# Prologue with one modulation transfer, tokens ahead of the folding weights, one-column modulation products and a late RMS factor

## The diff under test

The two transfers of `wmod_a` become one, and `small` moves to the queue of ScalarE. All tokens are loaded ahead of `kab` and `wqn`. The modulation columns sa and ca come from products with a one-column moving operand (`columns`) and are read from PSUM, where a broadcast row was multiplied with the identity and summed. `cq` is turned before its RMS factor is known; the factor is applied where the query products are read. Folding, turning and products change their order on TensorE, and `a_1`, `a_2` are taken in halves.

```diff
@@ -210,12 +209,13 @@
         block = ctx.enter_context(nc.Block())
 
 
-        CA_BANK, SA_BANK, MEAN_BANK, BIAS_BANK, CQ_BANK, CQT_BANK = 7, 5, 0, 1, 2, 7
-        XP_BANKS = (2, 7)
+        CA_BANK, SA_BANK, MEAN_BANK, BIAS_BANK, CQ_BANK, CQT_BANK = 5, 6, 0, 1, 2, 7
+        XP_BANKS = (3, 4, 6, 2)
+        ROT_BANKS = (2, 7)
         A1_BANK, A2_BANK = 3, 5
         WARM_BANK, REST_BANK = 6, 3
         MODB_BANK = 2
-        V2_BANKS, GA_BANK, GB_BANK = (4, 5, 5, 5), 2, 0
+        V2_BANKS, GA_BANK, GB_BANK = (4, 5, 5, 5), 4, 0
         ACC_BANK, OUT_BANK = 4, 5
         H2_BANKS, LG_BANK = (1, 6), 7
         QT_BANKS = (7, 3)
...
@@ -259,21 +259,24 @@
         def _(sp):
             HALF = NT // 2 * HID
             QCOL = NT * HID
-            sp.dma_start(small[:], small_d).then_inc(ld["small"], 16)
-            sp.dma_start(wmod_a[:, :, HID:], wmod_a_d[:, :, HID:]).then_inc(ld["mod_ca"], 16)
-            sp.dma_start(wmod_a[:, :, 0:HID], wmod_a_d[:, :, 0:HID]).then_inc(ld["mod_sa"], 16)
+            sp.dma_start(wmod_a[:], wmod_a_d).then_inc(ld["mod_a"], 16)
             sp.dma_start(w_in[:], w_in_d).then_inc(ld["win"], 16)
             sp.dma_start(x_tok[:, QCOL:], xk_d[:, QCOL:]).then_inc(ld["xk_q"], 16)
-            sp.dma_start(kab[:], kab_d).then_inc(ld["kab"], 16)
             for g in range(2):
+                cols = slice(g * HALF, (g + 1) * HALF)
+                sp.dma_start(x_tok[:, cols], xk_d[:, cols]).then_inc(ld[f"xk{g}"], 16)
+
+            def folding_weights(g):
                 cols = slice(g * 8 * QL, (g + 1) * 8 * QL)
                 sp.dma_start(wqn[:, cols], wqn_d[:, cols]).then_inc(ld[f"wqn{g}"], 16)
-                cols = slice(g * HALF, (g + 1) * HALF)
-                sp.dma_start(x_tok[:, cols], xk_d[:, cols]).then_inc(ld[f"xk{g}"], 16)
-            sp.dma_start(rope_s[:], rope_d).then_inc(ld["rope"], 16)
+
+            sp.dma_start(kab[:], kab_d).then_inc(ld["kab"], 16)
+            folding_weights(0)
             sp.dma_start(wqp1[:], wqp1_d).then_inc(ld["wqp"], 16)
             for g in range(2):
                 sp.dma_start(wqp2[QL2 * g:QL2 * (g + 1), :], wqp2_d[:, g * BANK:(g + 1) * BANK]).then_inc(ld["wqp"], 16)
+            sp.dma_start(rope_s[:], rope_d).then_inc(ld["rope"], 16)
+            folding_weights(1)
             sp.dma_start(mask_s[:], mask_d).then_inc(ld["mask"], 16)
             sp.dma_start(wmod_b[:], wmod_b_d).then_inc(ld["mod_b"], 16)
             sp.dma_start(oab[:], oab_d).then_inc(ld["oab"], 16)
...
@@ -296,56 +299,64 @@
 
         @block.scalar
         def _(act):
+            act.dma_start(small[:], small_d).then_inc(ld["small"], 16)
             act.dma_start(ident_s[:], ident_d).then_inc(ld["ident"], 16)
+
+            act.wait_ge(set_done, 1)
+            act.activation(table_s[:], warm_mat[:, 0:1], ACT.Silu).then_inc(table_done, 1)
+            act.wait_ge(ld["small"], 16)
+            act.activation(csil[:], c_s, ACT.Silu).then_inc(csil_done, 1)
             for g in range(2):
                 act.dma_start(qln2[QL2 * g:QL2 * (g + 1), :], small_d[0:QL2, C_QLN:C_QLN + 2]).then_inc(ld["qln2"], 16)
-            act.wait_ge(ld["small"], 16)
-            act.activation(csil[:], c_s, ACT.Silu).then_inc(csil_done, 1)
             act.wait_ge(ld["ident"], 16)
             act.activation(ident_b[:], ident, ACT.Copy).then_inc(round_done, 1)
 
+            act.wait_ge(table_done, 1)
             act.activation(table_s[:], ident[:, 0:1], ACT.Exp).then_inc(table_done, 1)
 
             def take_a1(g):
-                act.wait_ge(a_mm, 2)
-                act.activation(a_1[:, g * BANK:(g + 1) * BANK], ps[:, A1_BANK + g, :], ACT.Copy).then_inc(a1_done, 1)
+                act.wait_ge(a_mm, g + 1)
+                act.activation(a_1[:].rearrange("p (b c) -> p b c", b=2)[:, :, g * P * 2:(g + 1) * P * 2],
+                               ps[:, A1_BANK:A1_BANK + 2, g * P * 2:(g + 1) * P * 2], ACT.Copy).then_inc(a1_done, 1)
 
             def take_turned(j):
                 act.wait_ge(xp_mm, j + 1)
-                act.activation(x_t[:, 2 * j * HID:2 * (j + 1) * HID], ps[:, XP_BANKS[j % 2], :], ACT.Copy).then_inc(xp_done, 1)
+                act.activation(x_t[:, 2 * j * HID:2 * (j + 1) * HID], ps[:, XP_BANKS[j], :], ACT.Copy).then_inc(xp_done, 1)
 
             act.wait_ge(xq_mm, 1)
             act.activation(x_t[:, NT * HID:], ps[:, CQT_BANK, 0:HID], ACT.Copy).then_inc(xq_done, 1)
             act.wait_ge(bias_mm, 1)
             act.activation(b_row[:], ps[:, BIAS_BANK, 0:CIN], ACT.Copy).then_inc(brow_done, 1)
-
-            act.wait_ge(cq_done, 1)
-            act.activation(sq_q, cq[:], ACT.Square, accum_out=ssq[:, SQ:SQ + 1]).then_inc(sq_done, 1)
+            take_turned(0)
+            take_turned(1)
 
             act.wait_ge(qs_done, 2)
             act.wait_ge(cqt_mm, 1)
             act.activation(cq_t1[:], ps[:, CQT_BANK, 0:P], ACT.Copy, scale=q_s[:, 0:1]).then_inc(cqt_done, 1)
             act.activation(cq_t2[:], ps[:, CQT_BANK, P:2 * P], ACT.Copy, scale=q_s[:, 1:2]).then_inc(cqt_done, 1)
+            act.wait_ge(cq_done, 2)
+            act.activation(sq_q, cq[:, 0:QL], ACT.Square, accum_out=ssq[:, SQ:SQ + 1]).then_inc(sq_done, 1)
 
             def key_squares(g):
                 for t in range(4 * g, 4 * g + 4):
                     act.wait_ge(ck_done, t + 1)
                     act.activation(sq_k[:, t], ck[:, t, ROPE:CKV], ACT.Square, accum_out=ssq[:, t:t + 1]).then_inc(sq_done, 1)
 
-            take_turned(0)
-            take_turned(1)
-            take_a1(0)
-            take_a1(1)
             take_turned(2)
             take_turned(3)
+            take_a1(0)
             key_squares(0)
+            act.wait_ge(ld["mask"], 16)
+            act.activation(mask_b[:], mask_s[:], ACT.Copy).then_inc(round_done, 1)
             key_squares(1)
+            take_a1(1)
 
             def absorbed(g):
                 act.wait_ge(qp_mm, 3 + g)
                 act.wait_ge(sq_done, NT + 1)
-                act.activation(q_pairs[:, :, g, ROPE:DH],
-                               ps[:, A2_BANK + g, :].rearrange("p (n c) -> p n c", c=KVL), ACT.Copy).then_inc(qabs_done, 1)
+                act.wait_ge(rms_done, 1)
+                act.activation(q_pairs[:, :, g, ROPE:DH], ps[:, A2_BANK + g, :].rearrange("p (n c) -> p n c", c=KVL), ACT.Copy,
+                               scale=rms[:, SQ:SQ + 1]).then_inc(qabs_done, 1)
 
             def take_queries(j):
                 act.wait_ge(qt_mm, j + 1)
...
@@ -495,28 +504,17 @@
             dve.memset(euler[:], math.e).then_inc(set_done, 1)
             dve.memset(k_tok[:, :, DH:DH + 1], 1.0).then_inc(set_done, 1)
 
-            dve.wait_ge(csil_done, 1)
-            dve.tensor_copy(csb[:], csil[:].unsqueeze(2).to_broadcast([P, KH, P])).then_inc(csb_done, 1)
-
-            def mod_columns(bank, first, n):
-                dve.wait_ge(mod_mm, n)
-                row = ps[:, bank, 0:KH * P].rearrange("p (k j) -> p k j", k=KH)
-                dve.tensor_tensor(diag[:], row, ident.unsqueeze(1).to_broadcast([P, KH, P]), ALU.mult).then_inc(diag_done, 1)
-                dve.wait_ge(diag_done, n)
-                dve.tensor_reduce(mod_a[:, first:first + KH], diag[:], AX.X, ALU.add).then_inc(mod_done, 1)
-                dve.wait_ge(mod_done, n)
-
-
-            dve.wait_ge(ld["ident"], 16)
-            mod_columns(CA_BANK, KH, 1)
-            dve.tensor_scalar(ca_b[:], mod_a[:, KH:2 * KH].unsqueeze(2).to_broadcast([P, KH, P]), 1.0, 1.0 / HID, ALU.add,
+            dve.wait_ge(mod_mm, 1)
+            dve.tensor_scalar(ca_b[:], ps[:, CA_BANK, KH:2 * KH].unsqueeze(2).to_broadcast([P, KH, P]), 1.0, 1.0 / HID, ALU.add,
                               ALU.mult).then_inc(cab_done, 1)
-            mod_columns(SA_BANK, 0, 2)
-            dve.tensor_copy(sa_b[:], mod_a[:, 0:2].unsqueeze(2).to_broadcast([P, KH, P])).then_inc(sab_done, 1)
-
-            def take_a2():
-                dve.wait_ge(a_mm, 2)
-                dve.tensor_copy(a_2[:], ps[:, A2_BANK, :]).then_inc(a2_done, 1)
+            dve.tensor_scalar(mod_a[:, KH:2 * KH], ps[:, CA_BANK, KH:2 * KH], 1.0, None, ALU.add).then_inc(mod_done, 1)
+            dve.wait_ge(mod_mm, 2)
+            dve.tensor_copy(sa_b[:], ps[:, SA_BANK, 0:KH].unsqueeze(2).to_broadcast([P, KH, P])).then_inc(sab_done, 1)
+
+            def take_a2(g):
+                dve.wait_ge(a_mm, g + 1)
+                cols = slice(g * 2 * P, (g + 1) * 2 * P)
+                dve.tensor_copy(a_2[:, cols], ps[:, A2_BANK, cols]).then_inc(a2_done, 1)
 
             def statistics(tiles, before):
                 for t in tiles:
...
@@ -528,16 +526,16 @@
                 part = slice(tiles[0], tiles[-1] + 1)
                 dve.tensor_scalar(var_e[:, part], mv[:, part, 1], LN_EPS, None, ALU.add).then_inc(ln_var, 1)
 
-            dve.tensor_scalar(mod_a[:, KH:2 * KH], mod_a[:, KH:2 * KH], 1.0, None, ALU.add).then_inc(mod_done, 1)
             dve.wait_ge(ld["xk_q"], 16)
             statistics([SQ], 0)
 
```

(128 more changed lines are left out.)

## The computation

```python
mod = (silu(c) @ wmod).reshape(1, 6, 1, 256)          # sa, ca, ga, sb, cb, gb
h = layernorm(x) * (1 + ca) + sa                      # x: 1 x 1024 x 256
q = rmsnorm(h @ wq_a.T, q_a_ln_w) @ wq_b.T            # 192 latents, 16 heads of 128 + 64
q_nope, q_pe = split(q)
ckv = h @ wkv_a.T                                     # 64 latents and 64 rotary columns
kv, k_pe = rmsnorm(ckv[..., :64], kv_a_ln_w), ckv[..., 64:]
q_pe, k_pe = rope(q_pe), rope(k_pe)
q_abs = einsum('bhsd,hdc->bhsc', q_nope, q_absorb)
scores = (q_abs . kv + q_pe . k_pe) * SCALE, causal
att = softmax(scores) . kv, then out_absorb and wo
x = x + bounded(ga) * att
h = layernorm(x) * (1 + cb) + sb
x = x + bounded(gb) * moe(h)                          # 8 experts, top 2, silu gate
```

## Where the time went without the edit

| what | value |
|---|---|
| time, median of 2 runs | 114.72 us (114.1 to 115.34) |
| the profiled execution's own time | 115.39 us |
| its span, slowest core | 113.6 us |
| PE, DVE, ACT, POOL busy | 91%, 65%, 56%, 54% |
| query tokens issued | 3.33 us |
| first modulation product | 5.43 us |
| diagonal products and sums on DVE | 6.65 to 9.45 us |
| wo issued | 12.10 us |
| first turned queries | 33.33 us |

### One profiled run, no edit

One profiled execution on the slowest core, in us unless ns is written; L12 is line 12 of the kernel. 1 busy time (PEld: TensorE's weight loads), 2 busy tenths in 40 slices (PEclk: granted clock), 3 DMA queues, 4 the chain that ended last, 5 costly groups with the idle time before them and its releaser, 6 DMA issues.

```text
span 113.6 us, 2408 instructions; the slowest of 8 cores (111.3 to 113.6 us)
## 1 busy us (share of the span) xinstructions
PE 102.8 (91%) x874; PEld 85.0 (75%) x874; DVE 74.3 (65%) x213; ACT 63.3 (56%) x156; POOL 60.9 (54%) x54
## 2 busy tenths in 40 slices
PE   6963868979999999989999999999999699999990
PEld 6933467964278968776899899988898587788990
DVE  0146435677888799998869978686635678424471
ACT  1901116285079569695996969678687311235430
POOL 0000113039773089992592074949698897994420
PEclk9999999999989999999999999999999959999999
DMA  1889999999989999992000000000000000000001
GB/s 34 193 210 319 282 312 333 290 345 400 332 275 351 351 320 336 331 339 84 11 0 6 0 0 6 0 0 3 0 6 0 3 0 0 0 0 6 3 0 46
DMA packets 4332, 15.69 MB, mean 138 GB/s; under 512 B 736, under 2 KB 1760, under 8 KB 4064
## 3 DMA queue, kind: packets, MB, share of 16 engines
q1 hardware_dynamic: 4016, 15.47, 42.2%
q10 hardware_dynamic: 304, 0.07, 0.3%
HBM read 15.40 MB, written 0.13 MB: 137 GB/s over the span
## 4 chain that ended last, share of the span: by engine, by line
PE 59%; DVE 13%; DMA 9%; POOL 8%; issue 3%; SPq 3%; ACT 2%; DVEq 0%; ACTq 0%; POOLq 0%
PE ps L1257 11%; DMA wqn<-in_wqn 9%; POOL lo L877 6%; PE ps L1279 5%; PE ps L1081 5%; PE ps L1159 4%; PE ps L988 3%; PE ps L1101 3%; PE ps L994 3%; PE ps L1153 3%; PE ps L944 3%; PE ps L1121 3%; PE ps L1054 2%; DVE neg_sel L643 2%; PE ps L1131 2%
## 5 line engine op out<-in xcount | busy, mean ns | idle before, releaser
L877 POOL TENSOR_TENSOR lo_first<-w_first,w_hi 128x1536 fp32r<-128x1536 f32 x4 | 13.8, 3456 | 10.2 <-ACT w_hi L411 10.2
L799 POOL TENSOR_TENSOR rstd<-var_e,half_neg 128x4 f32<-128x4 f32 (+1 forms) x3 | 2.6, 867 | 18.7 <-DVE var_e L529 18.7
L391 ACT ACTIVATE probs<-ps,neg_use 128x128 f32<-128x128 f32 x32 | 8.9, 360 | 1.0 <-DVE neg_use L648 1.0
L773 DVE TENSOR_TENSOR act_lo<-ps,act_hi 128x256 fp32r<-128x256 f32 x8 | 3.4, 425 | 7.3 <-ACT act_hi L479 7.0
L479 ACT ACTIVATE act_hi<-ps 128x256 fp32r<-128x256 f32 x8 | 3.1, 386 | 8.7 <-PE ps L1266 8.6
L1153 PEld LDWEIGHTS ps<-v_either,probs_t 128*128 128x128 f32 x48 | 6.4, 190 | 1.3 <-issue 0.8
L1159 PE MATMUL ps<-k_tok,probs_t 128*64 128x65 f32 x192 | 7.4, 226 | 0.0
L401 ACT ACTIVATE probs_t<-ps 128x512 f32<-128x512 f32 x8 | 4.8, 606 | 4.1 <-PE ps L1121 4.1
L1159 PEld LDWEIGHTS ps<-k_tok,probs_t 128*64 128x64 f32 x192 | 6.2, 137 | 1.0
L1153 PE MATMUL ps<-v_either,probs_t 128*128 128x130 f32 x48 | 6.8, 278 | 0.1
L1081 PE MATMUL ps<-k_t,q_e 128*128 128x128 f32 x48 | 6.7, 275 | 0.0
(11 more groups left out here) (223 smaller groups left out, 303.4 us busy)
## 6 DMA issues: line engine op xcount, KB each, us to landing
w_first<-in_w_exp SPq DMA_DIRECT2D x4, 768.0 KB, 25.6
wo<-in_wo SPq DMA_DIRECT2D x1, 2048.0 KB, 25.0
wqn<-in_wqn SPq DMA_DIRECT2D x2, 768.0 KB, 12.4
wqn<-in_w_exp SPq DMA_DIRECT2D x2, 768.0 KB, 27.1
x_tok<-in_xk SPq DMA_DIRECT2D x2, 512.0 KB, 13.3
wmod_b<-in_wmod_b SPq DMA_DIRECT2D x1, 1024.0 KB, 17.7
x_t<-in_w_exp SPq DMA_DIRECT2D x1, 768.0 KB, 23.1
x_tok<-in_w_exp SPq DMA_DIRECT2D x1, 768.0 KB, 25.2
```

Source lines behind the costliest of these rows:

```text
L391: act.activation(probs[:, p % 2, u * P:(u + 1) * P], sx(p % 2)[:, u * P:(u + 1) * P], ACT.Exp, bias=bias[:, u:u + 1]).then_inc(exp_x, 1)
L877: pool.tensor_tensor(w_parts[e][1][:, :, parts], w_exp[e][:, :, parts], w_parts[e][0][:, :, parts].bitcast(F32), ALU.subtract).then_inc(lo ...
```

## Forecast, written ahead of the run

Transfers in queue order were taken to bound the start, then TensorE from 12.96 to 33.33 us. Tokens 1.5, split correction 0.3, idle 1.25, less 0.3 for waits, sum to 2.75 us: 111.8 us, range 110.4 to 113.8.

## On the chip

New time over old: 1.0226, so slower.

The changed kernel takes 117.2 us (median of 11 runs), the kernel before 115.26 us (median of 10 in the same job): ratio 1.0226, 95% interval 1.0162 to 1.0289. It is slower, clear of noise; whether by more than 2% the interval leaves open. The forecast was 111.8 us. Some executions of any of these kernels are slowed by a lower clock on the cores of one die; all ratios leave those out, while the medians are of all runs.

What follows compares the result with a forecast made beforehand.

Steps and rivals of the forecast that it cites:

- 0.3 us are enough for new small waits: Prologue up to the first turned queries: 0.3 us subtracted from the gain for new small waits.
- Query tokens land 1.2 to 1.7 us earlier: Start of the kernel: two issues (0.38 and 0.77 us) leave the place ahead of the query tokens, landing at about 10.1.
- The projection then starts near 11.3 us, since the tokens are what it waits for: Query projection on TensorE: start moves from 12.96 to near 11.3 us through earlier tokens and the split weight correction.
- Splitting the weight correction gives 0.3: Ahead of the query projection: doing the query columns of the weight correction first gives a further 0.3 us.
- Of the diagonal products nothing is to be gained: VectorE at the start: the diagonal products go away but end before the tokens land, so they give nothing more.
- The idle 1.25 us ahead of the first fold goes away: TensorE before the first fold of the query weights: turning tokens replaces the wait for wqn, gaining 1.25 us.
- The clock as the strongest way to slower, 116.5 us, with slower as a whole at 0.06: TensorE clock halved from 6 to 9 us until 20 us, doubling 4.5 us of work; slower by over 2%: 0.06.
- wo has a reserve of 3 us that is just used up: Load of wo: lands at 37.1 us, wanted by TensorE at 40.45; a gain of 3 us just uses up this reserve.
- The unit loop moves with the prologue: Unit loop behind the first turned queries: a fixed sequence that moves with them.
- The first turned queries come 2.75 us earlier: End of the prologue, 33.33 us before: the sum 1.5 + 0.3 + 1.25 - 0.3 gives 2.75 us.
- Nearly all of the gain reaches the end: Whole kernel: with the reserve of wo just used up, nearly all of the prologue gain reaches the end, giving 111.8 us.

## Looking back

### Why the prediction was wrong

**The main cause of the slowdown is a pair of transfers of 0.5 KB each.** They load `qln2`, the scale of the query latents. The change issues them on ScalarE's queue behind the Silu of the conditioning, which itself waits for the transfer of `small`. They land at 13.9 to 17.2 us, and the scale made of them stands ahead of `cq`, the query latents, in the program of VectorE. VectorE waited 1.1 to 4.6 us for them on all eight cores, and TensorE, which turns `cq` next, idled up to 4.10 us for it on five. With `qln2` alone put ahead of the Silu, the kernel went from 117.2 us (ratio 1.0226) to 115.27 us (ratio 1.0031 to the kernel before). With 16 warming products in place of eight, the same edit took the ratio from 1.0201 to 0.9881.

**The second cause ate the gain that was forecast.** TensorE ran at half speed in the modulation and up to the query projection on seven of eight cores: the mean product (`w_in` times `ca_b`) took 2.34 us in place of 1.24. Sixteen warming products in place of eight gave the full speed there, but the ratio was still 1.0201, since the wait for `qln2` took the time up. With both put right the ratio was 0.9881. So the two hide each other: 1.0226 as changed, 1.0031 and 1.0201 with one put right, 0.9881 with both. The slowest core of the changed kernel's profile shows the second cause most: its VectorE waited 1.84 us for `qln2`, but its TensorE did not idle for it.

The forecast was a ratio of 0.975. Of the 4.8 points up to 1.0226, putting `qln2` ahead of the Silu brought back 2.0, sixteen warming products 1.5 more, and 1.4 were missing even then.

By steps of the prediction:

- *0.3 us are enough for new small waits.* This is the step that failed, and the largest of the misses. The issue of `qln2`, which moved behind a wait, was left out: it cost VectorE 1.1 to 4.6 us and TensorE up to 4.10 us ahead of the turning of `cq`.
- *Query tokens land 1.2 to 1.7 us earlier.* Right: 8.6 us in place of 10.1.
- *The projection then starts near 11.3 us, since the tokens are what it waits for.* This step failed as well. In the kernel before, the second wide modulation product ended at 8.53 us and the tokens landed at 10.1, so 1.5 us off the tokens left the modulation as the last to arrive. And its operands came later: `small`, moved to ScalarE's queue, took 6.6 us in place of 1.9 on the slowest core, the Silu came at 7.41 us in place of 3.67, and the single `wmod_a` landed at 7.2. An early `small` does not cure this: with `small` first in SyncE's queue again, TensorE waited 1.52 to 3.14 us for `wmod_a`. The projection started at 15.83 us on the slowest core and at 13.6 in the mean of the cores (12.4 before); with both causes put right it was 11.6.
- *Splitting the weight correction gives 0.3.* Right: with the full speed it was 2.18 us from the mean product to the projection on seven cores, in place of 2.43 on most cores before.
- *Of the diagonal products nothing is to be gained.* It held, but the other side of that exchange was not priced: the eight one-column products took 3.57 us at the low speed and 1.84 to 1.95 at the full one; the two wide products had taken 1.10 and 1.13.
- *The idle 1.25 us ahead of the first fold goes away.* It did in the changed kernel, where everything ahead of the fold is late. With both causes put right a wait for `wqn` came back on three cores, 0.95 to 1.71 us.
- *The clock as the strongest way to slower, 116.5 us, with slower as a whole at 0.06.* The rival was the right one, at another place: the clock was low in the columns, the mean and the bias products ahead of the projection, and back at the full speed in most of the work between 15 and 20 us that the rival had doubled. On core 4 it read 0.50 from 9 to 12 us, after three us in which TensorE had been busy 1.50. The chance was far too low: the change took two warming products and the two wide products out of TensorE's work at the start and put an idle 2.84 us into it on the slowest core. The Trainium skill, "TensorE: Matmul & The Clock Gate", section "What's actually happening", says that "the default state is throttled, and activity releases the throttle". The trace agrees: with 16 warming products and nothing else changed all eight cores had the mean product at 1.24 us, and with `qln2` ahead of the Silu too, seven of eight.
- *wo has a reserve of 3 us that is just used up.* Right in that it costs nothing, too tight in its size: with both causes put right TensorE wanted it at 36.1 to 38.6 us, and on the core that wanted it first it was issued at 10.46 and landed 23.3 us later, at 33.8, 2.4 us ahead of use. The issue moved forward with the rest.
- *The unit loop moves with the prologue.* Right: from the first turned queries to the first expert product were 56.6 us before and 56.4 after, on the slowest cores.
- *The first turned queries come 2.75 us earlier.* With both causes put right they came 2.66 us earlier in the mean, but that is luck. The projection was 0.8 us earlier where the sum had 1.8, and the stretch from the projection to the turned queries was 1.9 us shorter (18.7 in place of 20.6) where it had 0.95. No run separates what shortened it.
- *Nearly all of the gain reaches the end.* Wrong even then. The mean span fell by 2.1 us over all runs (2.7 in the profiled execution), the slowest core by 1.3, and the slowest core is the metric. The cores lay 4.0 us apart, where they had been within 2.3, and the slowest of them had a fall of the clock behind the unit loop (0.50 from 88 to 92 us). The forecast had even taken 2.9 us off the 114.72, a little more than its sum.

The late landing of `small` is shown, its reason only in part. It lands with `wmod_a`: 6.6 and 6.5 us on the slowest core, 3.7 and 3.5 on core 0. In the kernel before, with `wmod_a` in two transfers and `small` moved to ScalarE's queue all the same, it took 1.6 to 2.5 us. The Trainium skill, "DMA: Bandwidth & Descriptors", section "Queues, rings and completion order", has each DMA engine take turns between the queues, but drain a whole packet of one before it switches. A small transfer that lands just behind a large one, as here on all eight cores (0.1 to 0.5 us later), agrees with that; how the packets were cut no run here shows. Splitting `wmod_a` again in the changed kernel was not tried. Nor is it settled how much of the low speed is owed to the one-column products themselves: cores 0 and 7 began them without a long wait (0.20 us on core 7) and stayed slow, while core 5 did the same and was fast. In the traces of the kernel before and of the changed kernel a lower clock (0.81 to 0.94) between 24 and 40 us on four and six cores adds to the figures of the slowest cores; the two kernels with 16 warming products, whose ratios are 1.0201 and 0.9881, do not have it.

### What to carry to other kernels

Price every issue that a change moves, the smallest too: ask behind which wait it now stands, and what stands behind its landing in the program of the engine that reads it. Issue nothing behind a data wait that could go ahead of it. When a transfer that sets the pace is moved forward, look for the next to arrive: here the modulation, which needs both the few bytes of `small` and the 512 KB of `wmod_a`, so that an early `small` gained nothing on top of an early `qln2` (1.0033 against 1.0031). Where an early stage of TensorE gets lighter or waits longer, let the warming reach to the first real product, and judge a gain on eight cores by the slowest one.

### What the hardware showed that was not expected

- A transfer of 30 KB in ScalarE's queue landed together with the 512 KB that SyncE had issued 0.01 us ahead of it: after 3.7 to 6.6 us, by core. Beside a first transfer of 256 KB it took 1.6 to 2.5 us.
- Two transfers of 0.5 KB took 7.7 to 8.9 us when issued at 4.5 to 7.4 us, in the midst of large loads, and 3.1 to 4.2 us when issued at 1.2 us in the kernel before.
- In the changed kernel the profile's granted clock read 1.00 on core 1 from 9 to 15 us, while the same product took 2.34 us there that takes 1.24 at full speed; cores 2 and 4 had 0.50 in their rows.
- With 16 warming products and nothing else changed, core 3 had 0.50 us of work from 12 to 16 us and a clock of 0.50 in the next four. Core 0 of the same execution idled 3.82 us in one piece ahead of the turning of `cq`, its clock read 1.00 from 9 to 20 us, and the key projection right behind took 1.95 us, where it took 3.45 on core 5 of the changed kernel.
